# Token norm of the expert stages on GpSimd, and the second mixer's moments in pairs of tiles

**Profile.** How to read it: one execution, slowest core, us unless ns; L and a number is a source line. 1 busy time by engine, 2 the same in 40 slices (tenths; PEclk the granted TensorE clock), 3 DMA queues, 4 the chain that set the end, 5 groups by cost and what they waited for, 6 DMA issues and landing times.

```text
span 1239.6 us, 24532 instructions
## 1 busy us (share of the span) xinstructions
PE 1106.5 (89%) x8868; PEld 795.7 (64%) x8868; DVE 917.1 (74%) x2232; ACT 756.5 (61%) x1488; POOL 664.3 (54%) x742
## 2 busy tenths in 40 slices
PE   5798988898889988988899999999989989899996
PEld 4566766666666766767466667666656566566664
DVE  5768878796868887775776755788888885766654
ACT  5675766677576767652766656464747553776661
POOL 2125645656445646675144655665656663166465
PEclk9998989898999999898999989999999999999998
DMA  9000000000000000000520100062525242123001
GB/s 296 1 2 1 2 2 1 1 2 1 2 2 1 2 2 1 2 1 9 171 77 26 65 2 1 16 115 46 98 38 101 57 88 94 61 77 129 17 19 51
DMA packets 98344, 52.05 MB, mean 42 GB/s; under 512 B 70884, under 2 KB 93544, under 8 KB 98000
## 3 DMA queue, kind: packets, MB, share of 16 engines
q1 hardware_dynamic: 97808, 49.89, 15.9%
q10 hardware_dynamic: 416, 0.59, 0.1%
HBM read 29.50 MB, written 4.19 MB: 27 GB/s over the span
## 4 chain that ended last, share of the span: by engine, by line
issue 16%; POOL 12%; PE 10%; POOLq 7%; DVE 4%; ACT 1%; DVEq 1%
PE ps L87 3%; PE ps L89 3%; PE ps L88 3%; POOL y L2035 2%; POOLq L2609 2%; POOLq L2616 2%; POOL m_y L2617 2%; POOL y L2021 1%; POOL X L2024 1%; POOL y L2018 1%; ACT y L1966 1%; POOL u L2049 1%; POOLq L2010 1%; DVE m_mn L2721 1%; POOLq L2634 1%
## 5 line engine op out<-in xcount | busy, mean ns | idle before, releaser
L87 PE MATMUL ps<-w,hp 128*128 128x256 f16 x768 | 210.2, 274 | 11.1 <-ACT m_y L2544 3.9
L88 PE MATMUL ps<-w,hp 128*128 128x256 f16 x768 | 210.1, 274 | 0.0
L89 PE MATMUL ps<-w,hp 128*128 128x256 f16 x768 | 210.1, 274 | 0.0
L2169 DVE TENSOR_TENSOR hp<-ps,hp 128x512 f16<-128x512 f32 x128 | 87.9, 688 | 76.8 <-ACT ps L1959 76.5
L1958 ACT ACTIVATE hp<-ps,b 128x512 f16<-128x512 f32 x128 | 89.1, 696 | 58.5 <-PE ps L89 56.7
L830 ACT ACTIVATE m_dbuf<-m_lw,m_cols 128x128 f32<-128x128 f32 x256 | 73.0, 375 | 53.9 <-PE m_lw L483 53.6
L87 PE MATMUL ps<-uf,w 128*128 128x512 f16 x256 | 98.1, 383 | 5.8 <-DVE uf L2144 3.1
L88 PE MATMUL ps<-uf,w 128*128 128x512 f16 x256 | 98.0, 383 | 0.0
L89 PE MATMUL ps<-uf,w 128*128 128x512 f16 x256 | 98.0, 383 | 0.0
L87 PEld LDWEIGHTS ps<-w,hp 128*128 128x128 f16 x768 | 75.4, 98 | 31.8 <-issue 7.9
L88 PEld LDWEIGHTS ps<-w,hp 128*128 128x128 f16 x768 | 75.4, 98 | 17.4 <-issue 0.3
(11 more groups left out here) (409 smaller groups left out, 3510.7 us busy)
## 6 DMA issues: line engine op xcount, KB each, us to landing
s<-in_e_w SPq DMA_DIRECT2D x30, 512.0 KB, 4.1
out<-X SPq DMA_DIRECT2D x7, 512.0 KB, 2.9
X<-in_x SPq DMA_DIRECT2D x3, 1024.0 KB, 11.3
sb<-in_e_b SPq DMA_DIRECT2D x16, 128.0 KB, 6.2
X<-in_x SPq DMA_DIRECT2D x2, 512.0 KB, 7.5
m_sz<-in_blocks SPq DMA_DIRECT2D x1, 1024.0 KB, 8.2
s<-in_e_w SPq DMA_DIRECT2D x8, 128.0 KB, 2.3
m_sel<-in_sel SPq DMA_DIRECT2D x1, 768.0 KB
```

The costliest lines, as they stand in the source:

```text
L87: pe.matmul(out, a[0], b[0], start=start, stop=False)
L88: pe.matmul(out, a[0], b[1], start=False, stop=False)
L89: return pe.matmul(out, a[1], b[0], start=False, stop=stop)
L2169: dve.tensor_tensor(hp[:, h % 2, 1, j, :], bank(i)[:, :], hp[:, h % 2, 0, j, :], ALU.subtract).then_inc(h_lo, 1)
```

**Timings so far.**

| what | value |
|---|---|
| time, median of 3 | 1235.06 us |
| time of the profiled execution | 1241.41 us |
| its span | 1239.6 us |
| busy PE / DVE / ACT / POOL | 1106.5 / 917.1 / 756.5 / 664.3 us |
| expert stage of layer 0, us from the span's start | about 588 to 800 |
| expert stage of layer 1 | about 1035 to 1239 |
| PE / DVE / ACT / POOL busy in 640 to 665 us | 23.71 / 17.80 / 17.06 / 16.37 us |
| the same in 740 to 765 us | 25.00 / 13.23 / 18.35 / 19.12 us |
| the same in 1135 to 1160 us | 25.00 / 16.04 / 17.99 / 16.37 us |
| granted TensorE clock in these three | 1.00 of full speed |

**Reference program.**

```python
def _L0_ffn_ref(x, Wr, br, W1, b1, W2, b2, gamma, beta):
    ...
    xf = x.reshape(N, D)
    h = gelu(einsum('nd,edf->enf', xf, W1) + b1[:, None, :], approximate=False)
    y = einsum('enf,efd->end', h, W2) + b2[:, None, :]
    out = einsum('ne,end->nd', w_dense, y).reshape(B, S, D)   # top 2 of 8 experts per image
    out = _layer_norm(out + x, gamma, beta)
    return out

x = x + _L0_conv_ref(_ln_c(x), ...)
t = t + _L0_ffn_ref(_ln_t(t), ...)      # _ln_t: (v - mean) / sqrt(var + 1e-5) per token
x = x + _L1_conv_ref(_ln_c(x), ...)     # its norm needs mean and variance of every token
t = t + _L1_ffn_ref(_ln_t(t), ...)
```

**Modification.** In both expert stages the norm of the tokens of half-batches 2 to 7 (and 0, as before) is written by GpSimd, between the roots of half-batch h - 2 and its tail, one half-batch ahead of the transposes; that of half-batch 1 stays on VectorE. The semaphores of the transposes follow. In the expert stage of layer 0 the moments of the second mixer's first eight tiles are taken two at a time behind units 0 to 3 of half-batch 4, with the variance behind unit 4, where all stood behind half-batch 4.

```diff
         def turn(h, k):
-            if k == 0 and h == 0:
-                pe.wait_ge(u_first, TH)
+            if k == 0 and h == 1:
+                pe.wait_ge(u_ready, TH)
             elif k == 0:
-                pe.wait_ge(u_ready, tile(h - 1, TH))
+                pe.wait_ge(u_first, TH * max(h, 1))
...
         def with_bias(h):
             if h % 2 == 0:
                 pool.wait_ge(b2_ready, h // 2 + 1)
-            if h >= 1:
-                pool.wait_ge(u_ready, tile(h - 1, TH))
+            if h == 1:
+                pool.wait_ge(u_ready, TH)
...
-        for n in range(TH):
-            pool.tensor_scalar(u[:, 0, n, :], row(X, n), K["ln_mean"][:, n:n + 1], K["ln_rstd"][:, n:n + 1],
-                               ALU.subtract, ALU.mult).then_inc(u_first, 1)
-        pool.drain()
+        def front_norm(h):
+
+            if h >= 2:
+                pool.wait_ge(ut_full, (h - 1) * KC)
+            for n in range(TH):
+                t = tile(h, n)
+                pool.tensor_scalar(u[:, h % 2, n, :], row(X, t), K["ln_mean"][:, t:t + 1], K["ln_rstd"][:, t:t + 1],
+                                   ALU.subtract, ALU.mult).then_inc(u_first, 1)
+            pool.drain()
+
+        front_norm(0)
         with_bias(0)
         pool.wait_ge(small_in, 32)
+        pool.drain()
+        front_norm(2)
         with_bias(1)
         for h in range(2, NHF):
             roots(h - 2)
+            if h < LAST:
+                front_norm(h + 1)
             tail(h - 2)
             with_bias(h)
...
-        def front_norm(h, n):
-
-            if h >= 2 and n == 0:
-                dve.wait_ge(ub_ready, tile(h - 2, TH))
-                dve.wait_ge(ut_full, (h - 1) * KC)
-            t = tile(h, n)
-            dve.tensor_scalar(u[:, h % 2, n, :], X[:, t, :], K["ln_mean"][:, t:t + 1], K["ln_rstd"][:, t:t + 1],
+        def front_norm(n):
+            t = tile(1, n)
+            dve.tensor_scalar(u[:, 1, n, :], X[:, t, :], K["ln_mean"][:, t:t + 1], K["ln_rstd"][:, t:t + 1],
                               ALU.subtract, ALU.mult).then_inc(u_ready, 1)
...
+        def v_moments(j):
+            dve.wait_ge(z_done, NT)
+            for n in range(2 * j, 2 * j + 2):
+                dve.bn_stats(st6[:, n, :], X[:, n, :])
+
         def v_variance():
-            dve.wait_ge(z_done, NT)
-            for n in range(NT):
-                dve.bn_stats(st6[:, n, :], X[:, n, :])
             dve.drain()
...
         for n in range(TH):
-            front_norm(1, n)
+            front_norm(n)
         for h in range(NHF):
             b = h // 2
             for j in range(NU):
...
                 if h >= 1:
-                    if j < TH and h < LAST:
-                        front_norm(h + 1, j)
                     if j % 2 == 1:
                         sum_rows(h - 1, j // 2)
+                if layer == 0 and h == 4 and j < NT // 2:
+                    v_moments(j)
+                if layer == 0 and h == 4 and j == NT // 2:
+                    v_variance()
...
             if h >= 1:
                 sum_stats(h - 1)
-            if layer == 0 and h == 4:
-                v_variance()
```

**Outcome.** Faster: a run takes 1.2% less time than it did.

The changed kernel took 1222.0 us, the median of 4 runs (1221.66 to 1226.68), against 1235.66 us before (4 runs, 1234.82 to 1236.46): 13.7 us less, ratio 0.9882 with a 95% interval of 0.9846 to 0.9919. Run once more on another chip it took 1222.68 us against 1240.17 us, ratio 0.9864 (0.9844 to 0.9883).

A forecast was written before the change was run, and what follows sets the result against it. TensorE was taken to set the pace in both expert stages, waiting 11.6 us on u; 11.6 - 1.8 gave about 10 us less, 1235 to 1225 us, 8 times in 10 between 1219 and 1232 us.

The forecast's parts named there:

- TensorE sets the pace and stops in front of the transposes: Both expert stages: TensorE busy 23 to 25 of most 25 us, stopping nearly every half-batch before u's transposes.
- 11.6 us lie on the path, at most 14.6 us: TensorE's waits on u: matmul side 6.7 us in the first expert stage, 4.9 us in the second; weight-load side 8.3 and 6.3.
- Why u was late: Expert stages: VectorE writes the four normalised tiles one by one between its low-part subtractions.
- I leave 1 to 2 us of small remaining waits: Before u's transposes: u comes just before it is needed, leaving 1 to 2 us of waits over all half-batches.
- GpSimd keeps up: Expert stages: GpSimd waits 7.5 us before each root, 7.6 us in the second stage; new work some 5.7 us with a drain.
- The moments meet VectorE's slack: First expert stage: the second mixer's moments, spread over four steps, fit VectorE's slack, and the 3.3 us wait goes.
- The mixer's last roots come 2 to 3 us late, which the four banks cover: Extra GpSimd work delays the mixer's two last roots and one VectorE wait 2 to 3 us; TensorE's hidden-unit banks should cover it.
- The way to the other side: GpSimd's norm stretches under VectorE's work: 1 us more per half-batch over 13, about 1248 us; slower by over 0.2%: chance 0.08.

**Why the prediction was right, and where its sum fell short.**

The main cause: TensorE, which is busy nearly without a break in the expert stages, no longer waits for the normalised tokens u in front of their transposes. Before, its weight-load side shows 12 such waits with 14.6 us in all; in the changed kernel there is none. The whole kernel went from 1235.66 to 1222.0 us, 13.7 us less (ratio 0.9882, 0.9846 to 0.9919), and from 1240.17 to 1222.68 us on another chip.

In the two traces the expert stages became 10.9 + 6.9 = 17.8 us shorter. Three parts make this up:

- 13.1 us came with the norm's move to GpSimd. With the moments in pairs alone the stages took 185.83 and 186.71 us, in the changed kernel 178.91 and 180.55 us. The weight-load side of the former has 13.7 us of waits on u.
- 4.0 us came with the moments in pairs, all in layer 0's stage (189.81 to 185.83 us): 0.9 us of waits, and about 3.1 us of clock behind the longest wait.
- 0.8 us was no part of the change. It lies in layer 1's stage (187.48 to 186.71 us), between two kernels with the same instructions there, and the trace of the kernel before alone has a stretch at a lower clock in it (0.66 in 1036 to 1041 us).

The first 580 us, where nothing was changed and which vary by several us from run to run, took 3.0 us back in this pair of traces.

How the steps of the prediction fared:

- "TensorE sets the pace and stops in front of the transposes": right. With the norm on GpSimd and the moments put back in one block the kernel still gained (1223.96 us, ratio 0.9872); with the moments in pairs alone it took 1236.37 us (ratio 0.9975).
- "11.6 us lie on the path, at most 14.6 us": this step failed in size. I took the matmul side's row, 9 waits with 11.6 us. In layer 1's stage, where no moments and no long wait disturb it, the norm's move gave back 186.71 - 180.55 = 6.2 us; the weight-load side had 6.3 us of waits there and the matmul side 4.9 us. The rows of one half-batch of the kernel before show the difference:

```profile
664.36 0.27 PE L89 MATMUL ps<-w,hp 128*128 128x256 f16 x1
666.27 0.66 PE L1856 MATMUL ps<-ident,u 128*128 128x128 f32 x4 [1.63 <-DVE u L2128]
...
664.25 0.10 PEld L89 LDWEIGHTS ps<-w,hp 128*128 128x128 f16 x1
666.26 0.42 PEld L1856 LDWEIGHTS ps<-ident,u 128*128 128x128 f32 x4 [1.91 <-DVE u L2128]
```

  A matmul of this group starts every 0.11 us but is recorded as 0.27 us long, with a modelled end, and so the idle time behind the last one comes out 0.28 us too short beside the weight load's. Nine waits lose 2.5 us by this, and three more of 0.16 us do not show on the matmul side at all. Together that is the 3.0 us between the rows.
- Why u was late, the prediction said in part: the norms stood between VectorE's other work. They were also stretched. The last norm of the half-batch above took 0.89 us instead of 0.41 us, beside GpSimd's additions, and TensorE went on as it ended:

```profile
665.32 0.89 DVE L2128 TENSOR_SCALAR u<-X,ln_mean,ln_rstd 128x256 f32<-128x256 f32 x1
...
662.26 3.80 POOL L2021 TENSOR_TENSOR y<-y,bet 128x256 f32<-128x256 f32 x4
```

  In 9 of the 12 half-batches the last norm took 0.81 to 0.90 us, in the other three 0.53 us. By an estimate from these durations against 0.41 us, some 4.6 us of the 14.6 us of waiting are this stretch; no run took it apart.
- "I leave 1 to 2 us of small remaining waits": none was left. The norm ended 1.0 us before the transposes began (707.79 against 708.83 us in the half-batch looked at), and GpSimd's 56 operations took 1215 to 1225 ns each, all alike.
- The step that was missing: the clock. In the trace of the kernel before, TensorE's clock fell to 0.50 within the 3.3 us wait and stayed there until about 6 us after it. In the seven other traces the same place is at 1.00. When the moments alone were spread, the half-batch of 28.34 us fell to 23.64 us, by some 1.7 us of waiting and 3.1 us of clock; the one before it grew by 0.8 us, from 21.98 to 22.77 us, since u came later there. Whether the other executions of the kernel before pay this too is open: the one profiled took 1241.41 us, 5.75 us above the median, and the kernel with the moments in pairs alone took 1236.37 against 1239.20 us, a gain with an interval from 0.1 to 6.2 us. The Trainium skill, TensorE: Matmul & The Clock Gate, section "HAM oscillation — how this bites in real kernels", describes how a wait between groups of matmuls makes the next group start at the lower clock; this trace agrees, with 0.50 behind the 3.3 us wait, while the waits of up to 1.6 us in the kernel with the moments in pairs left the clock of that stretch at 1.00.
- "GpSimd keeps up": right. It had 7.5 us to spare before each root. The prediction put the new work at 5.7 us; it was 5.0 us in the half-batch looked at (702.96 to 707.95 us). GpSimd still idles some 3 us before each root ((26.3 - 12.9)/5 = 2.7 us and (31.5 - 12.9)/6 = 3.1 us, its longest wait left out), where 7.5 - 5.7 leaves 1.8 us, though the half-batches are shorter. One help the prediction did not name: the norm now fills a wait of GpSimd for ScalarE behind the roots (5.6 us in layer 0's stage before, 1.8 us after).
- "The moments meet VectorE's slack": right, and they would have met it in one block too. The block of 3.7 us cost nothing in the kernel where u came from GpSimd (22.34 us in that stretch against 22.52 us). It had cost time only because u stood behind it in VectorE's order.
- "The mixer's last roots come 2 to 3 us late, which the four banks cover": right in kind, smaller in size. VectorE waited 1.4 us for them, and TensorE showed no wait.
- The way to the other side, GpSimd's operations stretching under VectorE's work, did not come. The changed kernel's norms did not stretch at all. Its price of 13 us counted 13 half-batches; 12 get their u by the moved norm (half-batches 2 to 7 of both stages).

Is it the engine or the time? With the norm on VectorE, but written at the end of the half-batch before, the expert stages took 179.48 and 180.85 us against 178.75 and 180.73 us with the norm on GpSimd, and the kernel 1225.19 us against 1222.68 us. With the norm on GpSimd and the same work left on VectorE for nothing, the stages took 1.4 us more in all. So in the expert stages most of the gain is u's earlier hour, and little is VectorE's lighter load. That last kernel's whole time was 6.0 us above the changed kernel, though. The second mixer, where the instructions are the same, has 2.1 us of this, in both of its profiles together with one more fall of TensorE's clock; why is not shown, and 2.5 us are not located at all. That the lighter load helps outside the stages is therefore not excluded.

**What to carry to other kernels.**

When a busy engine waits for a small product of another one, look at where that product stands in its maker's order before counting loads: a 1.6 us piece that stood behind other work cost 1 us per half-batch, and 3.7 us of unrelated work mattered only through it. Handing it to a slower engine with idle time, three times as slow here, is as good as writing it earlier on the same engine. For the size of the gain, take TensorE's waits from the weight-load row, which the modelled ends of matmuls do not shorten, and look at TensorE's granted clock behind each longer wait. Before crediting a change with a difference of two traces, compare the stretches whose instructions are the same in both.

**What the runs showed of the hardware.**

- The same norm, 128x256 float32 with two scalars per partition, took 1219 ns on GpSimd and 407 ns on VectorE, while a 128x256 multiply or add of two tensors took GpSimd about 0.72 us: the operation with one tensor input was the slower one there.
- On VectorE the norm took up to 976 ns instead of 406 ns before the change. That one, at 706.65 us, ran beside two of GpSimd's multiplies and an addition, and every VectorE norm over 500 ns in that trace ran beside such two-tensor operations of GpSimd. In a kernel in which VectorE computed the norm a second time, into a spare tile, while GpSimd computed it too, one of its traces has spare norms of up to 944 ns beside GpSimd's multiplies, and of at most 714 ns beside GpSimd's norm. GpSimd's norm took up to 1514 ns there; that one, at 723.56 us, ran beside two spare norms of 402 ns each and two low-part subtractions of 682 ns. The Trainium skill, GPSIMD Engine Reference, section "1. Specifications", says that GpSimd shares its SBUF interfaces with VectorE and contends with some of its instructions. These rows fit it; which instruction held which was not measured apart here.
- Within a wait of 3.3 us TensorE's clock fell to 0.50 of full speed, and the first 6 us of work behind it ran at that clock; waits of up to 1.6 us in other kernels of this study left it at 1.00 in that stretch. One profile of the kernel before shows the fall, and whether each of its runs has it is open.
- The first 580 us have the same instructions in all kernels here and took 579.6 to 585.8 us, with a granted clock of 0.95 in the shortest and 0.93 in the longest. Which of the two follows from the other was not shown.
